# A graph-attention kernel on eight cores: ten warm-up matmuls in place of twenty, and new orders and PSUM banks on every engine

**Profile.** How to read it: one execution, slowest core, us unless ns; L and a number is a source line. 1 busy time by engine, 2 the same in 40 slices (tenths; PEclk the granted TensorE clock), 3 DMA queues, 4 the chain that set the end, 5 groups by cost and what they waited for, 6 DMA issues and landing times.

```text
span 105.4 us, 2056 instructions; the slowest of 8 cores (104.8 to 105.4 us)
## 1 busy us (share of the span) xinstructions
PE 94.9 (90%) x604; PEld 82.8 (79%) x604; DVE 64.3 (61%) x250; ACT 77.4 (73%) x208; POOL 44.3 (42%) x88
## 2 busy tenths in 40 slices
PE   4999799999699999999999999999999999999700
PEld 4997568986597987876899899999989999976500
DVE  0000342969798748947559867956429755967870
ACT  3200288985939999999999999999999977567000
POOL 4000000174064028067758995394072990034570
PEclk9999999999999999999999999999999999999995
DMA  0799998999400000000000000000000002002022
GB/s 5 207 233 273 294 309 220 310 320 281 146 3 3 0 6 0 0 0 0 3 0 0 6 3 0 0 0 3 6 0 0 0 0 100 6 0 82 21 100 100
DMA packets 8541, 8.01 MB, mean 76 GB/s; under 512 B 593, under 2 KB 8273, under 8 KB 8530
## 3 DMA queue, kind: packets, MB, share of 16 engines
q1 hardware_dynamic: 8384, 7.87, 25.5%
q10 hardware_dynamic: 146, 0.01, 0.1%
HBM read 6.83 MB, written 1.05 MB: 75 GB/s over the span
## 4 chain that ended last, share of the span: by engine, by line
PE 71%; ACT 11%; DVE 9%; issue 4%; POOL 1%; POOLq 1%; DVEq 0%; ACTq 0%
PE PS L1046 13%; PE PS L1036 11%; PE PS L983 9%; PE PS L996 8%; PE PS L960 7%; PE PS L1018 6%; PE PS L1008 4%; PE PS L969 4%; PE PS L1025 3%; ACT PS L380 3%; ACT probB L399 3%; PE PS L935 2%; PE PS L953 2%; PE PS L1055 1%; DVE y L657 1%
## 5 line engine op out<-in xcount | busy, mean ns | idle before, releaser
L290 POOL TENSOR_SCALAR probB<-probB,rdenB 128x256 f32<-128x256 f32 x32 | 14.9, 483 | 13.4 <-DVE rdenB L651 13.3
L399 ACT ACTIVATE probB<-probB,aminB 128x256 f32<-128x256 f32 x32 | 16.1, 541 | 0.0
L1046 PE MATMUL PS<-probTB,VB 128*128 128x256 f32 x64 | 15.9, 381 | 0.0
L380 ACT ACTIVATE PS<-PS,VB 128x256 f32<-128x256 f32 x32 | 12.9, 465 | 0.0
L624 DVE CUSTOM_DVE_ANT_0 probB<-PS,gate_bc 128x256 f32<-128x256 f32 x32 | 12.1, 419 | 0.9 <-ACT PS L380 0.9
L1046 PEld LDWEIGHTS PS<-probTB,VB 128*128 128x128 f32 x64 | 11.3, 190 | 1.1
L257 POOL TENSOR_SCALAR_AFFINE_SELECT gate_bc<-gate_bc 128x128 bf16<-128x128 bf16 x8 | 2.2, 308 | 20.8 <-DVE gate_bc L618 20.8
L983 PE MATMUL PS<-WhB,inhB 128*128 128x260 f32 x32 | 9.7, 302 | 1.1 <-DVE inlB L679 1.0
L373 ACT ACTIVATE VA<-PS 128x258 f32<-128x258 f32 x8 | 3.1, 387 | 10.1 <-PE PS L969 9.8
L996 PE MATMUL PS<-WhC,inhC 128*128 128x258 f32 x32 | 10.3, 321 | 0.0
L412 ACT ACTIVATE probTB<-PS 128x512 f32<-128x512 f32 x16 | 9.3, 611 | 0.6 <-PE PS L1018 0.6
(11 more groups left out here) (105 smaller groups left out, 239.2 us busy)
## 6 DMA issues: line engine op xcount, KB each, us to landing
xTin<-x_t SPq DMA_DIRECT2D x4, 256.0 KB, 6.4
adj_in<-adj SPq DMA_DIRECT2D x4, 256.0 KB, 6.7
xres<-x SPq DMA_DIRECT2D x4, 256.0 KB, 8.1
adjT_in<-adj_t SPq DMA_DIRECT2D x4, 256.0 KB, 8.4
out<-y SPq DMA_DIRECT2D x3, 256.0 KB, 2.1
WTB<-L_gnn_W_t SPq DMA_DIRECT2D x1, 512.0 KB, 9.4
WB<-L_gnn_W SPq DMA_DIRECT2D x2, 256.0 KB, 8.2
WTC<-L_gnn_W_t SPq DMA_DIRECT2D x1, 512.0 KB, 9.1
```

What stands on the lines that cost most here:

```text
L290: last = pool.tensor_scalar(p, p, B.rden[t.at][:, k, h:h + 1], 1.0, ALU.mult, ALU.mult)
L380: return nc.scalar.activation(PS[b][:, o:o + N], PS[b][:, 0:N], ACT.Prelu, bias=L.V[t.slot][:, k, h, 1:2], alpha=SLOPE)
L399: last = nc.scalar.activation(p, p, ACT.Exp, bias=B.amin[t.at][:, k, h:h + 1], scale=-1.0, accum_out=den[t.at][:, k, h:h + 1])
L1046: last = nc.tensor.matmul(PS[b][:, o:o + N], B.V[t.slot][:, k, h, 2:B.F + 2], B.probT[h][t.slot][:, k, :], start=(k == 0), stop=(k == NT - 1))
```

**Timings so far.**

| | us |
|---|---|
| median of 3 runs | 107.68 (107.68 to 107.89) |
| the profiled execution, its own time | 107.11 |
| its span on the slowest core | 105.4 (104.8 to 105.4 over the cores) |
| TensorE matmuls busy | 94.9 (90%) |
| ScalarE busy | 77.4 (73%) |
| VectorE busy | 64.3 (61%) |
| GpSimd busy | 44.3 (42%) |
| chain that ended last, share on TensorE | 71% |

**Computes.**

```python
Wh = jnp.matmul(h, W)                                  # layer A
e = e_i[:, :, None] + e_j[:, None, :]
e = jax.nn.leaky_relu(e, negative_slope=ALPHA)
e = jnp.where(adj == 0, MASK_VAL, e)
attention = jax.nn.softmax(e, axis=2)
h_prime = jnp.matmul(attention, Wh)
return jax.nn.elu(h_prime)
...
xl = (x @ W).reshape(B, N, H, F)                       # layers B (H=4) and C (H=1)
e = jax.nn.leaky_relu(asrc[:, :, None, :] + adst[:, None, :, :], NEG_SLOPE)
e = jnp.where(mask[..., None], e, NEG_INF)
attn = jax.nn.softmax(e, axis=1)
out = jnp.einsum('bsdh,bshf->bdhf', attn, xl)
...
x = _layernorm(x + _L0_gnn_ref(x, adj, L0_gnn_W, L0_gnn_a), axis=-1)
x = _layernorm(x + _L1_gnn_ref(adj, x, L1_gnn_W1, ...), axis=-1)
```

**Patch.** The warm-up runs 10 matmuls where it ran 20, and writes bank 2 in place of bank 0. The lists of GpSimd, ScalarE, VectorE and TensorE hold the same operations in another order, and most PSUM operations use another bank. The list of loads is the same. The final residual is written into `y0`, where it had a buffer of its own, `y2`. `L.cols` has the values of `L.nth`. The diff is cut to its declarations, the whole GpSimd list, the beginnings of the other three, and the ends of those of VectorE and TensorE; the middles are reordered in the same way.

```diff
--- before.py
+++ after.py
@@ -109,7 +109,8 @@
         den = slots("den", [P, NT, B.H], count=NB)
         y0 = slots("y0", [P, NT, D], count=NB)
         hidT = slots("hidT", [P, B.H, N])
-        y2 = slots("y2", [P, NT, D], count=NB)
+
+        y2 = y0
 
         PS = [ctx.enter_context(nc.psum_tensor(f"PS{i}", [P, BANK], F32)) for i in range(8)]
 
@@ -158,6 +159,7 @@
         graphs = [Graph(i) for i in range(NB)]
         CONSTANTS = 4 + 2 * SLOTS
         A.nth, B.nth, C.nth = 1, 2, 3
+        A.cols, B.cols, C.cols = 1, 2, 3
 
         def pair(g):
...
+            rstd_first(t0)
+            split_weights(B)
             diagonal(t0)
-            split_weights(B)
-            rstd_first(t0)
             rstd_first(t1)
             normalise_first(t1)
+            scale(3, t0)
+            scale(2, t0)
+            scale(1, t0)
+            scale(0, t0)
+            rstd_first(t2)
             diagonal(t1)
+            normalise_first(t2)
             diagonal(t2)
-            scale(0, t0)
-            scale(1, t0)
-            scale(2, t0)
-            rstd_first(t2)
-            normalise_first(t2)
-            diagonal(t3)
+            split_weights(C)
+            scale(1, t1)
+            low_c(1, t0)
             scale(0, t1)
-            scale(1, t1)
-            scale(3, t0)
-            scale(3, t1)
-            scale(2, t1)
-            split_weights(C)
             low_c(0, t0)
-            low_c(1, t0)
             rstd_first(t3)
             normalise_first(t3)
+            scale(2, t1)
+            scale(3, t1)
+            scale(3, t2)
+            diagonal(t3)
+            low_c(0, t1)
+            scale(2, t2)
             low_c(1, t1)
-            scale(3, t2)
+            rstd(t0)
+            normalise(t0)
             scale(0, t2)
             scale(1, t2)
-            scale(2, t2)
-            low_c(0, t1)
-            scale(2, t3)
             scale(0, t3)
             scale(1, t3)
+            scale(2, t3)
+            scale(3, t3)
+            low_c(1, t2)
             low_c(0, t2)
-            low_c(1, t2)
-            rstd(t0)
-            scale(3, t3)
-            normalise(t0)
             rstd(t1)
             normalise(t1)
             rstd(t2)
             normalise(t2)
+            rstd_row(0, t3)
             rstd_row(1, t3)
-            rstd_row(0, t3)
...
             load_small()
             load_table()
-            values(A, 1, 0, 0, t0)
-            values(A, 0, 0, 2, t0)
-            leaky_both(A, 2, t0)
-            values(A, 0, 0, 0, t1)
+            values(A, 1, 0, 1, t0)
+            values(A, 0, 0, 7, t0)
+            leaky_both(A, 4, t0)
+            values(A, 0, 0, 3, t1)
+            exp_row(A, 0, t0)
             exp_row(A, 1, t0)
-            values(A, 1, 0, 1, t1)
-            exp_row(A, 0, t0)
-            copy_row(A, 1, 2, t0)
-            copy_row(A, 0, 0, t0)
-            leaky_both(A, 1, t1)
-            elu_exp_first(1, 2, t0)
-            relu_first(1, 2, t0)
-            elu_exp_first(0, 0, t0)
+            values(A, 1, 0, 0, t1)
+            copy_row(A, 0, 4, t0)
+            copy_row(A, 1, 6, t0)
+            leaky_both(A, 7, t1)
+            elu_exp_first(0, 3, t0)
+            relu_first(0, 3, t0)
+            elu_exp_first(1, 0, t0)
             exp_row(A, 1, t1)
+            relu_first(1, 0, t0)
             exp_row(A, 0, t1)
-            relu_first(0, 0, t0)
-            copy_row(A, 1, 2, t1)
+            values(A, 0, 0, 4, t2)
+            copy_row(A, 0, 1, t1)
+            copy_row(A, 1, 5, t1)
+            values(A, 1, 0, 7, t2)
...
             t0, t1, t2, t3 = graphs
             score_columns(A, 0)
-            finish_b1(1)
+            finish_b1(6)
             make_gate_a(t0)
-            least_row(A, 1, 2, t0)
-            least_row(A, 0, 2, t0)
+            least_row(A, 0, 4, t0)
+            least_row(A, 1, 4, t0)
             make_gate_a(t1)
-            inverse_sum(A, 1, 2, t0)
-            least_row(A, 0, 1, t1)
-            inverse_sum(A, 0, 0, t0)
-            least_row(A, 1, 1, t1)
-            residual_exp(1, 2, t0)
-            residual_sum(1, 2, t0)
+            inverse_sum(A, 0, 3, t0)
+            least_row(A, 0, 7, t1)
+            least_row(A, 1, 7, t1)
+            inverse_sum(A, 1, 0, t0)
+            residual_exp(0, 3, t0)
+            make_gate_b(t0)
+            residual_sum(0, 3, t0)
+            residual_exp(1, 0, t0)
+            residual_sum(1, 0, t0)
+            stats(A, t0)
             make_gate_a(t2)
-            score_columns(B, 3)
-            make_gate_b(t0)
-            residual_exp(0, 0, t0)
-            residual_sum(0, 0, t0)
-            inverse_sum(A, 1, 2, t1)
-            stats(A, t0)
             meanvar(A, t0)
+            variance(t0)
+            score_columns(B, 2)
+            normalise_now(t0)
...
+            inverse_sum(C, 1, 0, t2)
+            least_row(C, 1, 2, t3)
+            inverse_sum(C, 0, 7, t2)
+            norm_last(1, 0, t2)
+            norm_last(0, 7, t2)
             stats(C, t2)
             meanvar(C, t2)
-            inverse_sum(C, 1, 4, t3)
-            norm_last(1, 4, t3)
-            inverse_sum(C, 0, 3, t3)
-            norm_last(0, 3, t3)
+            inverse_sum(C, 0, 6, t3)
+            norm_last(0, 6, t3)
+            inverse_sum(C, 1, 5, t3)
+            stats_row(0, t3)
+            norm_last(1, 5, t3)
             stats_row(1, t3)
-            stats_row(0, t3)
+            normalise_row(0, t3)
             normalise_row(1, t3)
-            normalise_row(0, t3)
...
-                take_bank(b, [s_wab], L.nth)
+                take_bank(b, [s_wab], L.cols)
                 pe.wait_ge(s_small, 2 * DMA)
...
                     pe.wait_ge(A.s_wld, DMA)
-                    pe.wait_ge(s_wab, A.nth)
+                    pe.wait_ge(s_wab, A.cols)
...
             pe.wait_ge(s_cst, CONSTANTS)
             t0, t1, t2, t3 = graphs
-            warm_up(0, 20)
+            warm_up(2, 10)
             score_sums(A, 0)
-            bias_rows(1)
-            project_a(1, 0, t0)
-            project_a(0, 2, t0)
-            spread(A, 0, 2, t0)
-            project_a(0, 0, t1)
-            project_a(1, 1, t1)
-            transpose_row(A, 1, 2, t0)
-            spread(A, 0, 1, t1)
-            transpose_row(A, 0, 0, t0)
-            weigh(A, 1, 2, t0)
-            weigh(A, 0, 0, t0)
-            score_sums(B, 3)
-            transpose_row(A, 1, 2, t1)
+            bias_rows(6)
+            project_a(1, 1, t0)
+            project_a(0, 7, t0)
+            spread(A, 0, 4, t0)
+            project_a(0, 3, t1)
+            project_a(1, 0, t1)
+            transpose_row(A, 0, 4, t0)
+            transpose_row(A, 1, 6, t0)
+            spread(A, 0, 7, t1)
+            weigh(A, 0, 3, t0)
+            weigh(A, 1, 0, t0)
+            score_sums(B, 2)
+            transpose_row(A, 1, 5, t1)
+            project_a(0, 4, t2)
             transpose_row(A, 0, 1, t1)
-            project_a(0, 4, t2)
-            weigh(A, 1, 2, t1)
+            project_a(1, 7, t2)
             weigh(A, 0, 1, t1)
-            project_a(0, 4, t3)
-            project_a(1, 0, t2)
+            spread(A, 0, 7, t2)
+            weigh(A, 1, 5, t1)
+            transpose_x1(3, t0)
             project_a(1, 2, t3)
-            transpose_x1(0, t0)
-            spread(A, 0, 4, t2)
-            spread(A, 0, 2, t3)
-            project(1, 1, 0, t0)
-            project(1, 0, 1, t0)
-            project(0, 0, 3, t0)
-            project(0, 1, 0, t0)
-            transpose_row(A, 0, 1, t2)
-            spread(B, 0, 3, t0)
-            transpose_row(A, 1, 4, t2)
-            spread(B, 2, 0, t0)
-            spread(B, 3, 1, t0)
-            weigh(A, 0, 5, t2)
+            project_a(0, 7, t3)
+            transpose_row(A, 1, 0, t2)
+            project(0, 0, 6, t0)
+            spread(A, 0, 4, t3)
+            project(1, 0, 2, t0)
+            transpose_row(A, 0, 3, t2)
...
-            project_half(0, 1, False, 4, t3)
-            transpose_row(C, 0, 2, t2)
-            transpose_row(C, 1, 3, t2)
-            spread(C, 0, 4, t3)
-            weigh(C, 1, 3, t2)
-            weigh(C, 0, 2, t2)
-            transpose_row(C, 1, 4, t3)
-            transpose_row(C, 0, 3, t3)
-            weigh(C, 1, 4, t3)
-            weigh(C, 0, 3, t3)
+            project_half(0, 0, True, 0, t3)
+            spread(C, 0, 5, t2)
+            project_half(0, 1, False, 0, t3)
+            project_half(1, 1, True, 4, t3)
+            project_half(1, 0, False, 4, t3)
+            transpose_row(C, 1, 5, t2)
+            transpose_row(C, 0, 1, t2)
+            spread(C, 0, 2, t3)
+            weigh(C, 1, 0, t2)
+            weigh(C, 0, 7, t2)
+            transpose_row(C, 0, 5, t3)
+            transpose_row(C, 1, 2, t3)
+            weigh(C, 0, 6, t3)
+            weigh(C, 1, 5, t3)
```

(391 more changed lines are left out.)

136 lines of the change are left out of this document (removed).

**Predicted.** The prediction took TensorE to bound the time, with ScalarE close behind, and only the start to shift the plan: 107.68 - 2.1 for the earlier projection + 0.3 for slow matmuls and stalls = 105.9 us, between 104.3 and 108.1.

**Outcome.** Change in run time: -3.4%.

The changed kernel takes 0.966 times the time of the kernel before (95% interval 0.962 to 0.970): 103.95 us against 107.68 us. Left out of this are two of its four executions, which took 116.1 and 116.7 us with a mean granted clock of about 0.8 on some cores of one die.

The account below looks back on a forecast made before the run.

Parts of the forecast that it names:

- the term that it counted on: Start of the span: half the warm-up matmuls gone, first projection of layer A 2.1 us sooner.
- one that it put at nothing: Lists of all engines: the new order taken as neutral, with no term in the sum.
- The warm-up lies on the path; the projection starts 2.1 us sooner, when its load lands.: Layer A's first projection, at 10.45 us before, starts near 8.3 us, once the first graph's load lands: 2.1 us sooner.
- 0.3 us for slow matmuls: TensorE's start: 0.3 us taken off for matmuls before full pace and for stalls on later, unmoved loads.
- The new order is neutral, since the idle time it could remove is about what a bank conflict would cost.: TensorE: removable idle of 0.45 us from 40 to 80 us and 1.23 from 20 to 40, about a bank conflict's cost.
- Banks and order may open gaps in the filled stretch: Filled stretch: 15 stalls of 0.2 us on TensorE or ScalarE, or a late graph load, give 108.9 us; slower 0.19.

**Why the direction was right and the reason mostly wrong.**

**The main cause.** The new order of the lists (with the banks that go with it) made the kernel faster, not the shorter warm-up. With the new order and 20 warm-up matmuls it takes 103.16 us, 0.958 times the kernel before (0.956 to 0.960); with ten, 103.95 us. From the first row spread of layer A to the last matmul, TensorE waits or runs below its pace for 3.6 us instead of 7.4 (stretches of 82.47 and 86.25 us, less about 78.9 us of matmuls at full pace, an estimate). The prediction had the direction right by luck: the term that it counted on did not come on the slowest core, and one that it put at nothing carried the gain.

**"The warm-up lies on the path; the projection starts 2.1 us sooner, when its load lands."** This is the first step that failed. On some cores the start came about as forecast: the projection began at 7.25 us on core 4 and at 7.90 and 7.97 us on cores 1 and 3, with no wait for a load, and at 7.71 and 8.81 us on cores 6 and 7, the only two where the load of the first graph ended last. On cores 0, 2 and 5 the ten warm-up matmuls ended at 6.1 us, where 5.1 to 5.8 was forecast, the projection began at 9.56 us, and its eight records took 3.81 us instead of 2.01. The score sums took 1.71 us instead of 0.95 and the bias row 2.07 instead of 1.12. I took off 0.3 us for slow matmuls; at half pace the ten warm-up matmuls, sums, row and projections cost those cores all of the 2.1 us and 0.76 us more, counted at the first row spread (13.89 us against 13.13 on the slowest core before). The time is that of the slowest core, so cores that ended 3.7 us sooner than it (98.5 us) gave nothing. The Trainium skill, in "TensorE: Matmul & The Clock Gate", Part 1: The HAM clock gate, says that the array runs at 1.2 GHz until activity releases it, and that the moment depends on where the first matmul falls for a free-running monitor. The trace agrees that the moment differs between cores with the same list, but by far more than the 0.5 us either way that this section gives: core 4 left the 1.2 GHz level during its warm-up (3.95 us for ten matmuls against 4.64 on core 0), cores 0, 2 and 5 at about 14.2 us, by their durations. Here the measurement decides.

**"The new order is neutral, since the idle time it could remove is about what a bank conflict would cost."** This is the step that cost most: it was sized at 0 and measured -3.5 us in the middle of the span and -0.5 us in the tail. With the warm-up left at 20 matmuls, the new order alone with its banks took 4.5 us off the time (103.16 us against 107.70). I read the idle time off TensorE's busy share, 0.45 us from 40 to 80 us and 1.23 us from 20 to 40. The ends of pipelined matmuls are modelled, so that column fills short waits: counting the matmuls against time gives about 1.9 and 2.8 us for these two stretches, an estimate, and 7.4 us from the first spread to the last matmul. The row that told of it was on the other engine: ScalarE, which is full from 40 to 80 us (39.49 of 40), was busy for only 16.04 of the 20 us from 20 to 40. After the change it is busy for 18.40 us of them.

**The link from ScalarE's early holes to the end** is shown by undoing one part. With the new order and 20 warm-up matmuls, I put two transposes of graph 2 back behind four projections, as the kernel before had them. ScalarE then stood for 2.11 us up to 30.99 us, and the kernel took 104.70 us instead of 103.16. That one placement carries about 1.5 us; in the new order the same transposes stand before and between the projections.

**The reverse does not follow.** Closing ScalarE's wait of 1.9 us in the old order by moving two row minima ahead on VectorE gave 107.87 us (1.002 times, 1.000 to 1.004): the wait went over to a transpose on TensorE, 2.1 us. Moving that transpose and its neighbour as well gave 107.91 us; waits of 1.1 us for the transposes and 0.8 us for row spreads took its place. The engines take their lists in order; "TensorE: Matmul & The Clock Gate", Architectural detail, of the Trainium skill calls ScalarE and VectorE strictly first in, first out, and the trace agrees: in the kernel before, a minimum whose input was there at about 28.2 us was begun at 29.98 us, after operations that stand ahead of it in VectorE's list. So a ready operation helps nobody while it stands behind one that is not ready, and one such place is not mended without the lists of its partners. Of the 3.8 us by which the stretch shrank with 20 warm-up matmuls, this placement accounts for 1.7; which further ones make up the other 2.1 us was not isolated.

**"Banks and order may open gaps in the filled stretch", the way to slower.** It did not happen. With 100 of 122 bank assignments changed and the old order, the kernel takes 107.79 us (1.002 times, 1.000 to 1.004). Those are not the banks of the changed kernel in its own order, so this shows that other banks neither cost nor gain by themselves, and no more.

**The size.** I predicted 105.9 us, at least 104.3. The sum had -2.1 and +0.3 us. In spans it was +0.8 at the start, -3.5 in the middle, -0.5 in the tail. With ten warm-up matmuls in the old order alone, no execution came to 105.9 us: the median was 108.91 us, from 106.64 to 109.91, and the slowest core of the one that was profiled stayed at half pace until about 17.9 us. In single executions the shorter warm-up thus gained 1.1 us or cost up to 2.2 us.

**What to carry to other kernels.**

When operations are reordered on several engines, judge it by the holes of every engine that is full later, from its first work on, and by matmuls counted against time, rather than by TensorE's busy share. A wait that one list move ends is worth something only if the next operation behind it is ready as well; follow the work through all lists before pricing it. Before cutting a warm-up, look at the durations of the first real matmuls on every core: the slowest sets the time, and it may be the one that stays at half pace.

**What the runs showed of the hardware.**

TensorE started every profile at half pace, the 1.2 GHz level (in the kernel before, core 0 has 11 warm-up records from 2 to 4 us and 21 matmul records from 6 to 8 us), and the cores of one execution left it at different times. With ten warm-up matmuls in the new order the same eight projection records take 1.98 us on core 4 and 3.81 on core 0. The windows read a granted clock of 1.00 on core 0 throughout its first 20 us all the same: the clock entries of its trace begin only at 14.5 us, and before the first entry the windows read 1.00. Half pace at the start is seen in durations only.

Other cores had reached full pace and fell back, among them cores 6 and 7 of the changed kernel. From the windows of core 6 (length; TensorE busy, records; granted clock; DMA share; GB/s):

```profile
6.00:8.00 2.00, 1.59 (x6) 1.00 0.83 191
8.00:10.00 2.00, 2.00 (x6) 0.51 0.98 321
10.00:12.00 2.00, 1.48 (x6) 0.64 1.08 328
```

TensorE was idle for 0.41 us in the window before the clock fell. In the profile with ten warm-up matmuls and the old order six of eight cores fell back likewise; TensorE had been idle on them for 0.1 to 1.4 us ahead of the projections, and on core 5 the windows read 0.50 from 8 to 18 us. With 20 warm-up matmuls, in the old order and the new, no core read below full clock from 2 to 14 us, and the eight projection records took 2.01 us on all eight cores; with ten they took from 1.98 to 3.81 us over the two kernels. Why cores with one list differ so much is not settled by these runs.
